# Weight constants and scaled weights on GpSimd, split weights in another order

## What was changed

Three things move. The weight constants (half biases, g3rep, w4rep) go from VectorE in slot 3 to GpSimd in slot 1. Of the scaling of w1, VectorE keeps the three 128x1 steps, now inside slot 2 ahead of the keys' copy, and GpSimd does the 128x512 scaling and the two 128x256 twists, at the end of its slot 2. VectorE then splits the twisted weights (high and low) in slot 3, the straight high half in slot 4 and the straight low half in slot 5, where it did both high halves in slot 4 and both low halves in slot 5. The seven 128x1 coupling constants go from slot 3 to the first feed-forward stage. TensorE's side product now waits for the twisted split alone, and the straight product for the whole split.

```diff
@@ -244,7 +244,7 @@
         s_l2, s_h2 = sem("s_l2"), sem("s_h2")
         s_l3, s_h3 = sem("s_l3"), sem("s_h3")
         s_l4, s_th = sem("s_l4"), sem("s_th")
-        s_ct = sem("s_ct")
+        s_ct, s_const = sem("s_ct"), sem("s_const")
         s_mvu, s_upd = sem("s_mvu"), sem("s_upd")
         s_mvv, s_vupd = sem("s_mvv"), sem("s_vupd")
         s_ztok = sem("s_ztok")
@@ -273,7 +273,8 @@
 
 
         N_PARITY, N_MASK, N_BIAS, N_MAX, N_WO, N_ROW, N_SPREAD = 2, 3, 6, 9, 10, 11, 12
-        N_TWIST, N_CTOK, N_HIGH, N_SPLIT = 17, 24, 26, 28
+        N_SCALE, N_SIDE, N_SPLIT = 14, 16, 18
+        N_CONST, N_TWIST = 5, 8
 
         block = stack.enter_context(nc.Block())
 
@@ -448,6 +449,26 @@
             eng.memset(va[:], 1.0).then_inc(s_pool0, 1)
             eng.memset(minus_half[:], -0.5).then_inc(s_pool0, 1)
             eng.wait_ge(s_pool0, 7)
+
+            def weight_constants():
+                eng.wait_ge(s_w, n_weights)
+                eng.wait_ge(s_vec0, 7)
+                eng.tensor_scalar(half_b4[:], scal[:, 2:3], 0.5, None, ALU.mult).then_inc(s_const, 1)
+                eng.tensor_scalar(half_gb3[:], scal[:, 3:4], 0.5, None, ALU.mult).then_inc(s_const, 1)
+                eng.wait_ge(s_const, 2)
+                eng.tensor_scalar(g3rep[0:G2, :], ones[0:G2, :], g3col[0:G2, 0:1], None, ALU.mult).then_inc(s_const, 1)
+                eng.tensor_scalar(w4rep[0:M3, 0, :], ones[0:M3, :], w4col[0:M3, 0:1], None, ALU.mult).then_inc(s_const, 1)
+                eng.wait_ge(s_const, 4)
+                eng.tensor_scalar(w4rep[M3:P, 1, :], ones[M3:P, :], w4col[M3:P, 0:1], None, ALU.mult).then_inc(s_const, 1)
+                eng.wait_ge(s_const, N_CONST)
+
+            def scaled_weights():
+
+                eng.wait_ge(s_vec0, N_SCALE)
+                eng.tensor_scalar(w1, w1, w_inv[:, 0:1], W_SCALE, ALU.mult, ALU.mult).then_inc(s_const, 1)
+                eng.wait_ge(s_const, N_CONST + 1)
+                eng.tensor_scalar(w1_twist[:, 1, :], w1[:, 0, :], sign[:, 0:1], None, ALU.mult).then_inc(s_const, 1)
+                eng.tensor_scalar(w1_twist[:, 0, :], w1[:, 1, :], neg_sign[:, 0:1], None, ALU.mult).then_inc(s_const, 1)
 
             def query_scale(b):
 
@@ -603,6 +624,10 @@
                 if new is not None and 2 <= new < NB:
                     query_scale(new)
                     query_hat(new)
+                if i == 1:
+                    weight_constants()
+                if i == 2:
+                    scaled_weights()
                 if after_ffn(i):
                     coefficients(groups_before(i) - 1)
                 if place(i) != PARTS_FIRST:
@@ -657,26 +682,18 @@
                 eng.wait_ge(s_pe0, 2)
                 eng.tensor_copy(wo_t[:].rearrange("p k e -> p (k e)"), banks(X_BANK)).then_inc(s_vec0, 1)
 
-            def weight_constants():
+            def coupling_constants():
+
                 eng.wait_ge(s_w, n_weights)
-                eng.tensor_scalar(half_b4[:], scal[:, 2:3], 0.5, None, ALU.mult).then_inc(s_vec0, 1)
-                eng.tensor_scalar(half_gb3[:], scal[:, 3:4], 0.5, None, ALU.mult).then_inc(s_vec0, 1)
-                eng.tensor_scalar(g3rep[0:G2, :], ones[0:G2, :], g3col[0:G2, 0:1], None, ALU.mult).then_inc(s_vec0, 1)
-                eng.wait_ge(s_vec0, 7)
-                eng.tensor_scalar(w4rep[0:M3, 0, :], ones[0:M3, :], w4col[0:M3, 0:1], None, ALU.mult).then_inc(s_vec0, 1)
-                eng.tensor_scalar(w4rep[M3:P, 1, :], ones[M3:P, :], w4col[M3:P, 0:1], None, ALU.mult).then_inc(s_vec0, 1)
-                eng.tensor_scalar(c_tok[:], scal[:, 4:5], 0.3, None, ALU.mult).then_inc(s_vec0, 1)
-                eng.tensor_scalar(c_glob[:], scal[:, 4:5], 0.7, None, ALU.mult).then_inc(s_vec0, 1)
-
-            def coupling_constants():
-
-                eng.wait_ge(s_vec0, N_CTOK)
+                eng.tensor_scalar(c_tok[:], scal[:, 4:5], 0.3, None, ALU.mult).then_inc(s_ct, 1)
+                eng.tensor_scalar(c_glob[:], scal[:, 4:5], 0.7, None, ALU.mult).then_inc(s_ct, 1)
+                eng.wait_ge(s_ct, 1)
                 eng.tensor_scalar(ct_square[:], c_tok[:], c_tok[:, 0:1], None, ALU.mult).then_inc(s_ct, 1)
-                eng.wait_ge(s_ct, 1)
+                eng.wait_ge(s_ct, 3)
                 eng.tensor_scalar(ct_least[:], ct_square[:], CT_LEAST ** 2, 2 * CT_LEAST, ALU.is_lt, ALU.mult).then_inc(s_ct, 1)
-                eng.wait_ge(s_ct, 2)
+                eng.wait_ge(s_ct, 4)
                 eng.tensor_tensor(ct_safe[:], c_tok[:], ct_least[:], ALU.add).then_inc(s_ct, 1)
-                eng.wait_ge(s_ct, 3)
+                eng.wait_ge(s_ct, 5)
                 eng.tensor_scalar(ct_neg[:], ct_safe[:], -1.0, None, ALU.mult).then_inc(s_ct, 1)
                 eng.reciprocal(ct_inv[:], ct_safe[:]).then_inc(s_ct, 1)
 
@@ -690,22 +707,19 @@
                 eng.wait_ge(s_vec0, N_SPREAD)
                 eng.reciprocal(w_inv[:], w_max[:]).then_inc(s_vec0, 1)
                 eng.tensor_scalar(uv_scale[:], w_max[:], 1.0 / (F_SCALE * W_SCALE), None, ALU.mult).then_inc(s_vec0, 1)
-                eng.wait_ge(s_vec0, N_SPREAD + 1)
-                eng.tensor_scalar(w1, w1, w_inv[:, 0:1], W_SCALE, ALU.mult, ALU.mult).then_inc(s_vec0, 1)
-                eng.wait_ge(s_vec0, N_SPREAD + 3)
-                eng.tensor_scalar(w1_twist[:, 1, :], w1[:, 0, :], sign[:, 0:1], None, ALU.mult).then_inc(s_vec0, 1)
-                eng.tensor_scalar(w1_twist[:, 0, :], w1[:, 1, :], neg_sign[:, 0:1], None, ALU.mult) \
-                   .then_inc(s_vec0, 1)
-
-            def high_weights():
+
+            def split_twisted():
+                eng.wait_ge(s_const, N_TWIST)
+                eng.tensor_copy(w1t_hl[:, 0], w1_twist).then_inc(s_vec0, 1)
+                eng.wait_ge(s_vec0, N_SCALE + 1)
+                eng.tensor_tensor(w1t_hl[:, 1], w1_twist, w1t_hl[:, 0], ALU.subtract).then_inc(s_vec0, 1)
+
+            def high_straight():
                 eng.tensor_copy(w1_hl[:, 0], w1).then_inc(s_vec0, 1)
-                eng.wait_ge(s_vec0, N_TWIST)
-                eng.tensor_copy(w1t_hl[:, 0], w1_twist).then_inc(s_vec0, 1)
-
-            def low_weights():
-                eng.wait_ge(s_vec0, N_HIGH)
+
+            def low_straight():
+                eng.wait_ge(s_vec0, N_SIDE + 1)
                 eng.tensor_tensor(w1_hl[:, 1], w1, w1_hl[:, 0], ALU.subtract).then_inc(s_vec0, 1)
-                eng.tensor_tensor(w1t_hl[:, 1], w1_twist, w1t_hl[:, 0], ALU.subtract).then_inc(s_vec0, 1)
 
 
             def stats(b):
@@ -905,6 +919,8 @@
                             combine(b)
                     if place(i) in HIGH_AT:
                         high_half((i - LAG) // GROUP, HIGH_AT.index(place(i)))
+                    if i == 2:
+                        scale_weights()
                     if 0 <= nxt < NB:
                         keys_out(nxt)
                     if i == 1:
@@ -924,15 +940,12 @@
                     late = late[1:]
                     if i == 0:
                         first_constants()
-                    if i == 2:
-                        scale_weights()
                     if i == 3:
-                        weight_constants()
-                        coupling_constants()
+                        split_twisted()
                     if i == 4:
-                        high_weights()
+                        high_straight()
                     if i == 5:
-                        low_weights()
+                        low_straight()
                 else:
 
                     for m in range(EK):
@@ -941,11 +954,13 @@
                     for b in ahead_in_ffn(i):
                         stats(b)
                     high_half(i, 3)
+                    if i == 0:
+                        coupling_constants()
                     eng.wait_ge(s_gact, 3 * (i + 1))
                     eng.wait_ge(s_coef, COEFS * i)
                     eng.tensor_scalar(c_batch[:], gth[:], c_glob[:, 0:1], 0.1, ALU.mult, ALU.add).then_inc(s_gcs, 1)
                     eng.wait_ge(s_gcs, i + 1)
-                    eng.wait_ge(s_ct, 5)
+                    eng.wait_ge(s_ct, 7)
                     eng.tensor_scalar(r_batch[:], c_batch[:], ct_inv[:, 0:1], None, ALU.mult).then_inc(s_ratio, 1)
                     for p in range(CHUNKS):
                         update_both(i, p)
@@ -1331,7 +1346,8 @@
                 number, m = CHUNKS * g + block // EK, block % EK
                 halves = f_hl[:, number % 2]
                 if first == 0:
-                    eng.wait_ge(s_vec0, N_SPLIT)
+                    eng.wait_ge(s_vec0, N_SIDE)
+                    eng.wait_ge(s_const, N_CONST)
                     eng.wait_ge(s_fhi, number + 1)
                     if block:
                         eng.wait_ge(s_side, EK * g + block)
@@ -1365,6 +1381,7 @@
                 number = CHUNKS * g + chunk
                 halves = f_hl[:, number % 2]
                 if chunk == 0:
+                    eng.wait_ge(s_vec0, N_SPLIT)
```

## What the kernel has to compute

```python
q, k, v = heads(layernorm(x)), heads(ctx), heads(ctx)
logits = where(mask, -inf, tanh(q @ k.T * scale / 4) * exp(log_C))
x = x + (softmax(logits) @ v).merge() @ W_out.T

h = layernorm(x)
gf = sigmoid(mlp3(h.mean(tokens), gc_w1, gc_w2, gc_w3))      # one number a batch
out = h
for _ in range(3):
    tf = sigmoid(gelu(gelu(gelu(out @ cn_w1 + b1) @ cn_w2 + b2) @ cn_w3 + b3) @ cn_w4 + b4)
    coupling = 0.1 + adaptive_range * (0.7 * gf + 0.3 * tf - 0.5) * 2
    out = out + coupling * twist(out)      # twist: quarters [p_r, -p_i, -o_r, o_i]
x = x + out
```

## Baseline

| what | us |
|---|---|
| median of 3 runs | 1037.73 (1037.65 to 1038.47) |
| the profiled execution's own time | 1038.44 |
| its span, first to last instruction | 1036.6 |
| TensorE busy | 970.2 (94%) |
| ScalarE busy | 906.3 (87%) |
| VectorE busy | 811.5 (78%) |
| GpSimd busy | 607.6 (59%) |
| idle of GpSimd before its work of slots 2 and 3 | 5.81 and 3.60 |
| GpSimd on one 128x256 f32 scaling (mean) | 0.81 |
| idle of VectorE in the first feed-forward stage, up to 117.52, waiting for ScalarE | 2.35 |
| last of the 19 small weight loads issued, at | 18.5 |

### One profiled run, no edit

How to read it: one execution, slowest core, us unless ns; L and a number is a source line. 1 busy time by engine, 2 the same in 40 slices (tenths; PEclk the granted TensorE clock), 3 DMA queues, 4 the chain that set the end, 5 groups by cost and what they waited for, 6 DMA issues and landing times.

```text
span 1036.6 us, 21761 instructions
## 1 busy us (share of the span) xinstructions
PE 970.2 (94%) x7264; PEld 526.3 (51%) x7264; DVE 811.5 (78%) x1637; ACT 906.3 (87%) x1122; POOL 607.6 (59%) x1071
## 2 busy tenths in 40 slices
PE   6899999999999999999999999999999999997894
PEld 4556435654356544565455643556435654454432
DVE  4888885997679875997859978599776997688486
ACT  5999788997899978998889988899789997896586
POOL 4466706887078851988339881588706886076304
PEclk9999999999999999999999999999999999999997
DMA  4533002430033300432005310153002330021002
GB/s 118 100 60 61 1 2 47 105 91 1 1 76 91 76 1 2 101 91 50 2 1 121 91 31 1 39 113 86 6 1 69 88 86 1 1 46 42 11 2 81
DMA packets 191117, 51.70 MB, mean 50 GB/s; under 512 B 165920, under 2 KB 174624, under 8 KB 191008
## 3 DMA queue, kind: packets, MB, share of 16 engines
q1 hardware_dynamic: 191008, 50.31, 22.5%
HBM read 33.37 MB, written 16.78 MB: 48 GB/s over the span
## 4 chain that ended last, share of the span: by engine, by line
PE 50%; ACT 29%; issue 10%; DVE 9%; POOL 1%; DMA 1%; SPq 0%; POOLq 0%; DVEq 0%; ACTq 0%
ACT probs L1007 14%; PE ps L1392 12%; ACT probs L1013 10%; PE ps L1375 8%; PE ps L1278 5%; PE ps L1359 5%; PE ps L1309 5%; PE ps L1402 3%; PE ps L1294 3%; ACT f_t L1023 3%; PE ps L1423 2%; PE ps L1322 1%; DVE move_v L827 1%; DVE move_u L850 1%; ACT h L1041 1%
## 5 line engine op out<-in xcount | busy, mean ns | idle before, releaser
L1013 ACT ACTIVATE probs<-probs,exp_bias,clip 120x2048 f32<-120x2048 f32 x128 | 274.5, 2144 | 0.1
L1007 ACT ACTIVATE probs<-ps,u_scale 120x2048 f32<-120x2048 f32 x128 | 257.0, 2008 | 19.5 <-PE ps L1278 19.5
L1392 PE MATMUL ps<-h,w 128*128 128x512 f32 x384 | 190.1, 614 | 0.6
L1278 PE MATMUL ps<-q_t,k_t 32*120 32x256 f32 x2048 | 146.7, 400 | 21.5 <-ACT probs L1007 20.9
L741 DVE STREAM_TRANSPOSE o_t<-ps 128x512 f32<-128x512 f32 x128 | 90.5, 707 | 76.6 <-PE ps L1294 76.6
L1309 PE MATMUL ps<-wo_t,of_t 128*128 128x256 f32 x512 | 143.6, 403 | 1.4 <-DVE xy L766 1.4
L1294 PE MATMUL ps<-probs,va 120*32 120x256 f32 x2048 | 137.0, 385 | 2.9 <-ACT probs L1013 2.4
L509 POOL TENSOR_SCALAR tok_c<-tok_c,c_tok 128x32 f32<-128x32 f32 x8 | 2.3, 286 | 221.2 <-issue 221.2
L1278 PEld LDWEIGHTS ps<-q_t,k_t 32*120 32x120 f32 x2048 | 93.3, 178 | 60.2 <-issue 57.1
L1309 PEld LDWEIGHTS ps<-wo_t,of_t 128*128 128x128 f32 x512 | 86.9, 189 | 50.7 <-issue 42.1
L469 POOL TENSOR_SCALAR q_hat<-xy,neg,rstd 128x256 f32<-128x256 f32 x128 | 102.3, 806 | 11.0 <-POOL rstd L459 10.5
(11 more groups left out here) (152 smaller groups left out, 1781.9 us busy)
## 6 DMA issues: line engine op xcount, KB each, us to landing
xy<-in_x_dram SPq DMA_DIRECT2D x64, 256.0 KB, 3.3
out_dram<-xy SPq DMA_DIRECT2D x64, 256.0 KB, 2.0
cbuf<-in_ctx_dram SPq DMA_DIRECT2D x64, 120.0 KB, 2.7
va<-in_ctx_dram SPq DMA_DIRECT2D x64, 120.0 KB, 3.6
tok_c<-coup SPq DMA_DIRECT2D x256, 0.5 KB, 2.0
move_v<-in_L_xattn_W_out_dram SPq DMA_DIRECT2D x1, 256.0 KB, 5.3
move_u<-in_L_ffn_cn_w_dram SPq DMA_DIRECT2D x1, 256.0 KB, 3.3
w<-in_L_ffn_cn_w_dram SPq DMA_DIRECT2D x1, 128.0 KB, 3.0
```

Of the source, the lines that this page charges most:

```text
L1007: eng.activation(probs[:, b % 2, n * HALF:(n + 1) * HALF, :].rearrange("k h q -> k (h q)"), banks(SCORE_BANK, 4)[0:KEYS, :], ACT.Tanh, sca ...
L1013: eng.activation(p, p, ACT.Exp, scale=clip[0:KEYS, 0:1], bias=exp_bias[:, b:b + 1]).then_inc(s_exp, 1)
L1278: last = eng.matmul(banks(SCORE_BANK + r)[0:KEYS, odd * S:(odd + 1) * S], k_t[rows, b % 2, odd, n, :], q_t[rows, b % 2, n, :], start=True, ...
L1392: last = eng.matmul(banks(bank), w2[:, k, :], h1[:, p % 2, k, :], start=(k == 0), stop=(k == EK - 1))
```

## A guess before measuring

ScalarE was taken to set the pace in slots 2 to 6, 8.38 us a slot, as long as TensorE feeds it. Gains of 1.24 and about 1.3 us, 2.5 in all, took 1037.73 to 1035.2 us, range 1034.4 to 1036.6.

## On the chip

The kernel needs nearly the same time, 0.27% less.

The changed kernel took 1035.59 us (median of 9 runs, 1033.78 to 1036.82), the kernel before 1037.9 us (9 runs, 1037.65 to 1039.62). The ratio is 0.9973, 95% interval 0.9965 to 0.9981: faster by 2.0 to 3.6 us, 2.8 in the middle, while the medians are 2.3 us apart. The profiled execution took 1036.79 us, 1.65 us less than that of before. The runs of the changed kernel scatter over 3.0 us, and they fall in two groups by TensorE's granted clock: the five with a mean of 0.990 or 0.991 took 1035.59 to 1036.82 us, the four with 0.992 to 0.994 took 1033.78 to 1034.67 us.

A forecast was written before the change was run, and what follows sets the result against it.

The forecast's parts named there:

- TensorE's wait for the low half of the twisted weights in slot 6: Slot 6: TensorE waits 1.74 us for this half ahead of the scores, ScalarE then 1.24 us; the change ends it.
- The rest: Slots 2 to 5 and the stretch before 43.37: gains besides slot 6's wait, put at about 1.3 us.
- the sum of 2.5 us: Whole forecast gain: 1.24 us for the wait in slot 6 and about 1.3 us for everything else.
- The block of constants in slot 3 holds up the queries' copy.: Slot 3: VectorE's constants delay this copy 1.93 us, TensorE waits 0.61 us; a block of 1.1 us ends the wait.
- Slots 2, 4 and 5 get lighter, and that gives the rest.: Slots 2, 4, 5: less VectorE work returns most of the other 1.3 us, plus about 0.1 us before 43.37.
- The 0.1 us expected ahead of batch 0: Before batch 0's features at 43.37 us: lighter slots were to return about 0.1 us there.
- GpSimd's scaling and twists, about 3.2 us into a gap of 3.60.: GpSimd's idle gap of 3.60 us: the added work, 128x1024 elements, about 3.2 us from 0.81 us per 128x256, fits.
- The other way out: GpSimd overruns its gap, slows VectorE beside it, and the second norm comes late.: GpSimd's 3.60 us gap: overrun, slowed VectorE and late second-norm statistics eat the gain, giving 1038.3 us; no separate chance given.
- The coupling constants are hidden in the feed-forward stage.: Feed-forward stage: these constants, about 1 us, come ahead of 2.35 us in which VectorE idles waiting for ScalarE.
- Nothing else bounds, so the shift reaches the end nearly whole.: First 105 us: nothing else bounds there, so the gain of 2.5 us should reach the end nearly whole.

## Looking back

### Why the prediction was right, and where it missed

The main cause: in slots 2 to 6 ScalarE, which sets the pace at 8.38 us a slot, was starved by VectorE's constants for 2.65 us, and the change ends all of it; the four stretches between the features of batches 0 to 4 shrank from 36.17 to 33.54 us. The larger part, 1.63 us, is the order in which the weights are split and what TensorE waits for; 0.58 us are VectorE's block in slot 3, 0.41 us its block in slot 2. The measured medians, 1037.9 and 1035.59 us, lie 2.3 us apart (the ratio 0.9973 says 2.8); 1035.2 was forecast, 2.5 us below 1037.73.

- **TensorE's wait for the low half of the twisted weights in slot 6, put at 1.24 us, is the largest piece.** Right, and undersized by 0.39 us. The rest was put at 1.3 us (2.65 - 1.24 is 1.41) and gave 1.0, so the sum of 2.5 us came near the 2.63 us of the trace partly because two errors cancelled. With only the order of the split changed, all other constants left on VectorE, 1.63 of the 2.65 us came back: 1.37 in that slot and 0.26 in the next, which had started late because of it. With everything changed but the order, TensorE waited 1.53 us and ScalarE 1.03 us again, and 1.51 us were lost.
- **The block of constants in slot 3 holds up the queries' copy.** Right. VectorE's block went from 1.93 to 1.04 us (1.1 was estimated), and TensorE's 0.61 us wait before the keys is gone. With the seven coupling constants alone put back, the block was 1.99 us, the wait 0.59 us, and 0.50 to 0.56 us of the gain were lost. Seven instructions on 128x1 tiles, 0.96 us in all, were worth half a microsecond.
- **Slots 2, 4 and 5 get lighter, and that gives the rest.** Right for slot 2, wrong for slots 4 and 5. Slot 2 gave 0.41 us: with the coupling constants back in slot 3, so that only slot 2 was relieved ahead of it, the stretch from batch 0 to 1 lost 0.17 us instead of 0.58. But in that run slot 4 was light, and the stretch from batch 1 to 2 still lost its 0.41 us: slot 3 hands them on. And with the order alone changed, VectorE spent 1.03 and 1.37 us on constants in slots 4 and 5 (0.64 and 1.50 before), and nothing was lost there. The 0.28 us from batch 3 to 4 are what slot 6 hands on. The 0.1 us expected ahead of batch 0 came (0.09), but two executions differ by more than that at the start.
- **GpSimd's scaling and twists, about 3.2 us into a gap of 3.60.** Right in the sum, by luck in its parts: 3.15 us, 0.78 us of idle time left. The estimate took 0.81 us for each 128x256; the 128x512 scaling took only 0.69 us, and the two twists 1.44 and 0.94 us.
- **The other way out: GpSimd overruns its gap, slows VectorE beside it, and the second norm comes late.** This did not happen to an extent that costs anything. In slot 2 VectorE does start its normalization (L767) at 34.70 only, 0.50 us idle, while GpSimd scales from 33.89 to 34.58 and twists from 34.68. No run shows which of them held the other up, and the stretches behind it lost 0.00 to 0.01 us.
- **The coupling constants are hidden in the feed-forward stage.** Right: 0.96 us, ahead of a wait that still lasts 1.45 us.
- **Nothing else bounds, so the shift reaches the end nearly whole.** This step missed. The lead does last for 850 us (2.99 us at batch 8, 2.85 at batch 60), but in the profiled execution 1.2 us of it were lost in the last stage, a term that the forecast put at nothing. TensorE idles there for 3.48 us, its granted clock falls to 0.50 within this gap (0.74 is the mean of its last 2 us), and the first 12 products of 128x512 took 5.17 us, against 4.38 before. With 18 more products, whose results are thrown away, in the last two slots of the changed kernel the clock stayed at 1.00, those 12 products took 2.75 us, and the kernel took 1033.47 us. The kernel before with the same 18 products took 1036.88 us. How much of the lead the clock takes differs between executions: in five without the extra products, of five kernels, the 12 took 2.75 to 5.17 us behind the same gap. That the medians came out 2.3 us apart, so near the forecast, is therefore in part luck: of the nine runs of the changed kernel five with a mean clock of 0.990 or 0.991 took 1035.59 to 1036.82 us, and four with 0.992 to 0.994 took 1033.78 to 1034.67 us. With one more of the nine in the second group the median would have been some 1 us lower.

The Trainium skill, in "TensorE: Matmul & The Clock Gate", section "The HAM clock gate (the "warmup" mystery)", says that the array's clock is gated to half or full by how busy TensorE has recently been, and that the same kernel meets the gate at another phase from run to run. This case agrees: stretches at 0.50 and at 1.00, and the same 12 products at 5.17, 4.44, 4.38, 3.80 and 2.75 us in five executions. The changed kernel's runs scatter over 3.0 us without the extra products and over 1.3 us with them.

### What to carry to other kernels

Find the pace of the engine that bounds (here from one feature to the next, 8.38 us) and subtract it from the slots around a change: the remainder is all that the change can win in them. The order of a few small instructions can be more of it than moving work to another engine: here 1.63 us for the order alone, 1.14 us for all the rest. A late slot hands its lateness on, so a loss in a slot need not be caused by its own work. Where a pipeline drains and TensorE idles ahead of a dense stage, look at the granted clock before trusting a gain of a microsecond to the end, and if it drops, try to fill the gap with products whose results are thrown away.

### What was not expected

- **A tie of 0.13 us decides 1.0 us.** Ahead of the features of batch 61 two instructions start almost together: VectorE's normalization of the weighted values (o_n) and GpSimd's low half of the features (f_hl). The timeline of all engines in the changed kernel:

```profile
941.84 1.84 DVE L767 TENSOR_TENSOR o_n<-o_t,inv_sum 128x512 f32<-128x512 f32 x1
...
941.97 1.16 POOL L592 TENSOR_TENSOR f_hl<-f_t,f_hl 128x512 f16<-128x512 f32 x1
```

and, in the changed kernel with the filled last slots (ahead of the fill), the timelines of VectorE and of GpSimd:

```profile
942.00 0.70 DVE L767 TENSOR_TENSOR o_n<-o_t,inv_sum 128x512 f32<-128x512 f32 x1
```
```profile
942.12 1.60 POOL L592 TENSOR_TENSOR f_hl<-f_t,f_hl 128x512 f16<-128x512 f32 x1
```

  In one execution VectorE loses 1.1 us, in the other GpSimd 0.4, with starts 0.13 and 0.12 us apart. The features of batch 61 come 6.68 us after those of batch 60 in the first case and 5.66 in the second; batch 62 then takes 0.40 us back. All three traces with the constants on VectorE show the first form (6.65 to 6.67 us), three of the four with weights on GpSimd the second. Whether the change favours it is not shown. The Trainium skill, in "SBUF — State Buffer", section "Who interferes with whom", says that a VectorE instruction with two SBUF inputs contends with a GpSimd instruction that reads SBUF, that contention is an exclusive lock on the ports they share, and that the order of issue decides who waits. The trace agrees in kind: one of the two takes its usual time (1.16 or 0.70 us) and the other is longer. Which of them got in first can't be read from starts so close.
- **The clock also dips at the start, at another place each time:** at 0.50 around 11 to 14 us in the kernel before, around 20 to 22 us with everything changed but the order (0.45 us lost), around 18 to 22 us in the filled kernel before, and not at all in the profiled execution of the changed kernel. The 0.36 us by which that one is ahead before slot 2 may come in part from this. No run isolates it, and the clock is not all of it: the four other traces without a dip before the third tanh are 0.22 to 0.85 us ahead of the kernel before at that point.
